# Second attention: whole projection pieces in even units in place of half pieces in every unit

## The diff under test

A piece is no longer cut in two halves over an even and an odd unit. It is issued whole in the even unit, and the odd units, which have the value products, have no piece (only the two row transposes stay in units 12 and 13). The number and shape of all matmuls, and what each engine computes, are as before. The steps of the other engines that empty `out` move one unit forward: those of the next batch's value projections from units 28 and 30 to 27 and 29, the additions of the output from 10 and 12 to 9 and 11, and, through `TAKE`, those of the six projections with the rotations and splits that follow.

```diff
--- before.py
+++ after.py
@@ -979,7 +979,7 @@
     NROT = len(ROTATED)
     COPIES = (2, 3, 3)
     FIRST_PART = 14
-    TAKE = FIRST_PART + 2
+    TAKE = FIRST_PART + 1
     with ExitStack() as ctx:
         ph = Phase(nc, ctx, "q_")
         stats6 = ph.sb("stats6", [P, ST, 6])
@@ -1277,8 +1277,8 @@
                     if not last:
                         if i in (13, 14):
                             take_turned(b + 1, i - 13, out[:, :])
-                        if i in (28, 30):
-                            take_values(b + 1, i // 2 - 14, out, NPAIR * b + NPAIR // 2)
+                        if i in (27, 29):
+                            take_values(b + 1, i // 2 - 13, out, NPAIR * b + NPAIR // 2)
                         for r in range(NPART):
                             if i == TAKE + 2 * r:
                                 take_part(b + 1, r, out[:, :])
@@ -1374,8 +1374,8 @@
             def step_of(b, i, step, first=False, last=False, tail=False):
                 U = b * NU + i
                 if not tail:
-                    if not first and i in (10, 12):
-                        add_output(b - 1, (i - 10) // 2)
+                    if not first and i in (9, 11):
+                        add_output(b - 1, (i - 9) // 2)
                     if i == 0:
                         dve.wait_ge(mask_in, 16 * (b + 1))
                         step.later(dve.tensor_scalar(mask[:, :, :], mask_raw[:, :, :], FMIN, None, ALU.max))
@@ -1491,20 +1491,18 @@
 
             def piece(b, i, first, last):
 
-                if i in (4, 5, 6, 7):
-                    k, n = i // 2, i % 2
-                    if n == 0:
-                        pe.wait_ge(v_ready, NVAL * b + k)
-                    values(k, out, range(n * DC, (n + 1) * DC))
-                if i in (8, 9, 10, 11) and not first:
-                    s, n = (i - 8) // 2, i % 2
+                if i in (4, 6):
+                    k = i // 2
+                    pe.wait_ge(v_ready, NVAL * b + k)
+                    values(k, out)
+                if i in (8, 10) and not first:
                     if i == 8:
                         pe.wait_ge(wo_in, 16)
                         pe.wait_ge(v_ready, NVAL * (b + 1))
                         pe.wait_ge(ot_copied, NG // 2 * b)
-                    if i == 10:
+                    else:
                         pe.wait_ge(x_added, ST * b - 1)
-                    output(s, range(n * NG // 4, (n + 1) * NG // 4))
+                    output((i - 8) // 2)
                 if last:
                     return
                 if i in (12, 13):
@@ -1517,22 +1515,22 @@
                         pe.wait_ge(x_added, ST * b)
                     pe.wait_ge(xn_ready, ST * (b + 1) + s + 1)
                     transposed_tile(pe, out, xns[s], t).then_inc(xtp_ready, 1)
-                if FIRST_PART <= i < FIRST_PART + 2 * NPART:
-                    r, n = (i - FIRST_PART) // 2, (i - FIRST_PART) % 2
-                    if n == 0:
-                        if r == 0:
-                            pe.wait_ge(xt_ready, ST * (b + 2))
-                            pe.wait_ge(ctx_in, 16 * (b + 2))
-                        else:
-                            pe.wait_ge(part_out, NPART * (b + 1) + r)
-                    part(b + 1, r, out, range(n * DC, (n + 1) * DC))
-                i -= FIRST_PART + 2 * NPART
-                if i in (0, 1, 2, 3):
-                    if i == 0:
+                if i % 2:
+                    return
+                r = (i - FIRST_PART) // 2
+                if 0 <= r < NPART:
+                    if r == 0:
+                        pe.wait_ge(xt_ready, ST * (b + 2))
+                        pe.wait_ge(ctx_in, 16 * (b + 2))
+                    else:
+                        pe.wait_ge(part_out, NPART * (b + 1) + r)
+                    part(b + 1, r, out)
+                if r in (NPART, NPART + 1):
+                    if r == NPART:
                         pe.wait_ge(part_out, NPART * (b + 2))
-                    if i == 2:
+                    else:
                         pe.wait_ge(v_ready, NVAL * (b + 1) + 1)
-                    values(i // 2, out, range(i % 2 * DC, (i % 2 + 1) * DC))
+                    values(r - NPART, out)
 
             def step_of(b, i, first=False, last=False, tail=False):
                 U = b * NU + i
```

## What the kernel has to compute

```python
x = x + tanh(g_xattn[1]) * xattn1(layernorm(x), mask, ctx, Wq, Wk, Wv, Wo, gate)

def xattn1(h, mask, ctx, Wq, Wk, Wv, Wo, gate):          # 32 heads of 16
    q, k, v = heads(h @ Wq), heads(h @ Wk), heads(h @ Wv)
    q, k = rope(q), rope(k)
    w = softmax(q @ k.T * 0.25 + mask)                   # self part
    a_k, a_v = heads(ctx @ Wk), heads(ctx @ Wv)
    a = tanh(gate) * softmax(q @ a_k.T * 0.25)           # context part
    return merge(w @ v + a @ a_v) @ Wo
```

## The kernel as it stood

| | |
|---|---|
| time, median of 3 | 2970.92 us (2970.4 to 2971.37) |
| the profiled execution, its own time | 2971.41 us |
| its span in the trace | 2969.7 us |
| TensorE busy over the span | 2705.7 us (91%) |
| VectorE busy | 1281.7 us (43%) |
| ScalarE busy | 1039.0 us (35%) |
| GpSimd busy | 1172.7 us (39%) |
| score matmuls of the second attention, first to last start | 1466.8 to 2360.1 us |

### One profiled run, no edit

The page is one execution under the profiler, slowest core; times in us unless marked ns, Lnnn a source line. Parts: engine busy times, 40 slices in busy tenths (PEclk is TensorE's granted clock), DMA queues, the critical chain, the costliest instruction groups (busy, mean ns, idle before and its releaser), DMA issues. The chain is left out here.

```text
span 2969.7 us, 52469 instructions
## 1 busy us (share of the span) xinstructions
PE 2705.7 (91%) x15206; PEld 1853.8 (62%) x15207; DVE 1281.7 (43%) x3890; ACT 1039.0 (35%) x3134; POOL 1172.7 (39%) x1639
## 2 busy tenths in 40 slices
PE   7899979999999999998599998999999865999997
PEld 3464437777777767776476676766766552555554
DVE  5641111121111111111377878878778743333433
ACT  1120001111111111111288877777788810112211
POOL 1125702222322323222366766757757514122222
PEclk9989999999999999999799999999999955999999
DMA  6597627777777777775815516426335008354552
GB/s 246 208 418 302 254 74 212 224 225 223 242 216 222 238 200 220 223 228 144 234 57 120 140 43 140 120 62 141 87 69 143 2 2 301 117 172 162 179 191 76
DMA packets 211789, 510.66 MB, mean 172 GB/s; under 512 B 29284, under 2 KB 72548, under 8 KB 201376
## 3 DMA queue, kind: packets, MB, share of 16 engines
q1 hardware_dynamic: 153744, 361.44, 38.1%
q0 software_dynamic: 38032, 89.79, 11.8%
q10 hardware_dynamic: 19840, 57.32, 5.6%
HBM read 330.76 MB, written 184.52 MB: 174 GB/s over the span
## 5 line engine op out<-in xcount | busy, mean ns | idle before, releaser
L1175 POOL TENSOR_SCALAR q_prob<-q_prob,q_norm 128x256 f32<-128x256 f32 x1024 | 493.5, 500 | 307.8 <-DVE q_norm L1409 307.8
L762 POOL DMA_INDIRECT rows_added<-e_eo,e_back x129 | 200.0, 1551 | 732.6 <-DVE e_eo L862 693.2
L920 PE MATMUL e_po<-e_wd,e_h 128*128 128x512 f32 (+1 forms) x774 | 343.5, 593 | 1.2 <-issue 0.7
L368 PE MATMUL q_tps<-g_ident,q_prob 128*128 128x128 f32 x2048 | 279.0, 279 | 59.3 <-POOL q_prob L1175 57.9
L905 PE MATMUL e_pg<-e_xt,e_wg 128*128 128x224 f32 (+6 forms) x1536 | 312.3, 346 | 4.8 <-DVE e_h L856 3.4
L799 ACT ACTIVATE e_sg<-e_pg 128x192 f32<-128x192 f32 (+6 forms) x192 | 66.2, 347 | 714.9 <-PE e_pg L905 526.2
L908 PE MATMUL e_pu<-e_xt,e_wu 128*128 128x224 f32 (+6 forms) x1536 | 310.3, 345 | 0.0
L368 PEld LDWEIGHTS q_tps<-g_ident,q_prob 128*128 128x128 f32 x2048 | 220.6, 141 | 125.9 <-POOL q_prob L1175 106.6
L905 PEld LDWEIGHTS e_pg<-e_xt,e_wg 128*128 128x128 f32 (+1 forms) x1536 | 268.0, 182 | 49.3 <-issue 33.7
L1300 ACT ACTIVATE q_prob<-q_masked,q_ntop 128x256 f32<-128x256 f32 x512 | 256.3, 502 | 107.1 <-DVE q_ntop L1407 106.1
L908 PEld LDWEIGHTS e_pu<-e_xt,e_wu 128*128 128x128 f32 (+1 forms) x1536 | 267.0, 182 | 14.0 <-issue 1.3
(11 more groups left out here) (250 smaller groups left out, 4053.5 us busy)
## 6 DMA issues: line engine op xcount, KB each, us to landing
e_wg<-in_w_gate SPq DMA_DIRECT2D x64, 704.0 KB, 4.3
e_wu<-in_w_up SPq DMA_DIRECT2D x64, 704.0 KB, 6.3
expert_slots<-z_zero SPq DMA_DIRECT2D x32, 1160.0 KB, 30.0
e_xs<-expert_slots ACTq DMA_DIRECT2D x63, 580.0 KB, 6.9
e_wd<-in_w_down SPq DMA_DIRECT2D x128, 256.0 KB, 8.1
q_ks<-split SPq DMA_DIRECT2D x128, 256.0 KB, 5.5
x_wgu<-in_gate_up SPq DMA_DIRECT2D x15, 2048.0 KB, 9.3
split<-q_high SPq DMA_DIRECT2D x80, 256.0 KB, 2.7
```

Of the source, the lines that this page charges most:

```text
L368: mm = pe.transpose(psum[:, c * P:(c + 1) * P], src[:, c * P:(c + 1) * P], t.ident[:, :])
L762: pool.indirect_dma_start(out=d["y"], out_offset=bass.IndirectOffsetOnAxis(ap=back[p][:, s:s + 1], axis=0), in_=eo[p][:, s, :], in_offset= ...
L920: mm = pe.matmul(po[(CT * p + s) % 2][:, :], h[p][0:m, k, s * P:(s + 1) * P], wd[p][0:m, k, :], start=(k == 0), stop=(k == NF - 1))
L1175: pool.tensor_scalar(half, half, norm[(b * NU + u) % NN][:, k:k + 1], 1.0, ALU.mult, ALU.mult).then_inc(prob_ready, 1)
```

## Expected

The prediction took TensorE to set the pace, with VectorE's copy chain taking over behind short odd units. Waits of +34 us, additions +4 and GpSimd give-back -6 made +32 us: 3003 us, range 2980 to 3025.

## On the chip

Run time went up by 1.1%.

| | before | changed |
|---|---|---|
| time, median | 2970.66 us (2963.4 to 2971.37, 4 runs) | 3001.14 us (2998.86 to 3001.53, 4 runs) |
| profiled execution, its own time | 2971.41 us | 3001.01 us |
| span in the trace | 2969.7 us | 2999.3 us |
| TensorE busy | 2705.7 us | 2702.5 us |
| scores of the second attention, first to last start | 1466.8 to 2360.1 us | 1468.1 to 2389.3 us |

The changed kernel is slower: ratio 1.0107, 95% interval 1.0089 to 1.0124. The second attention grew by 27.8 of the 29.6 us by which the span grew (921.1 against 893.3 us from first to last score). TensorE was busy for 3 us less over the whole span and the kernel took 30 us more: the time lies between its instructions. The Trainium skill, "Perfetto Trace Analysis", in the note that opens the page, calls matmul busy time a bad measure of how near a kernel is to its limit.

The account below looks back on a forecast made before the run.

Parts of the forecast that it names:

- 86 pairs: Second attention: pairs said to grow, 10 in the first batch, 12 in each of six, 4 in the last; +34 us.
- The wait of the transposes for the copy: After each short odd unit, the next transposes wait for VectorE's copy; pair about 7.75 us, 0.4 longer, +34 us in all.
- The additions of the output, +4 us: Units 9 and 11: output additions, now ahead of VectorE's masking, add about 4 us.
- waits on GpSimd, -6 us: Late in a batch: a longer pair hides waits on GpSimd, giving back some 6 us.
- The saved switches: TensorE, each pair: one switch between groups saved, second half 1.7 us for 1.82, perhaps another 0.1 at the value products.
- the way to 2950 us: VectorE's copy comes in time, pairs stay TensorE-bound, saving 0.25 us times 86; faster by over 0.2% given 0.10.

## Looking back

### Why the prediction had the right time from a wrong sum

The forecast was 3003 us and the kernel took 3001.14 (2970.66 before). The wait that it rested on was there, but sized too large. Over half of the loss, TensorE waiting for a tile that ScalarE emptied too late, was not in it, and neither was a gain of 5 us from the clock. A pair below is an even unit with the odd one behind it, from score to score, named by the even unit; the lengths are of batches 1 to 6 as far as they ran at the full clock.

**The main cause, missing from the forecast.** The change has TensorE finish the value pieces of units 4 and 6 one unit earlier than before, and moves the steps that empty the shared PSUM tile by one unit for every kind of piece but this one: ScalarE still empties these two in its steps 6 and 8 (its work for these units), behind the exponentials of the odd unit ahead of them. TensorE, whose odd units are now short, comes to the next piece about 1 us too soon. In the trace it stands for 1.07 us ahead of the value piece of unit 6 and for 0.84 us ahead of the output projection of unit 8. The pairs of units that begin there grew from 7.38 and 7.36 to 8.96 and 8.69 us. With ScalarE emptying these pieces in steps 5 and 7 they took 7.62 and 7.60 us and the kernel 2983.2 us in place of 3001.1: 18 of the 30 us. In the traces the second attention fell from 921.1 to 905.0 us by it, 17 us at one clock. The forecast read the row of a projection in the timeline and took all 86 pairs to be alike. What would have shown it is in the diff: of the four kinds of piece that became whole, three had their emptying moved by one unit, and these had not.

**The wait of the transposes for the copy: right, but too large and counted too often.** The forecast said that an odd unit with only scores, transposes and value products is shorter than VectorE's chain from the scores to its copy of the transposed probabilities, so that the next transposes wait. That is so: the copy ends 3.06 us after the odd unit's score (forecast 3.05), and the transposes follow about 0.1 us behind it. The pair of units was to grow by 0.4 us and grew by 0.25, to 7.62 (forecast 7.75). Behind the released transposes the piece came after 0.90 us, where 1.03 had been set, and from the whole piece to the next score it was 3.55, where 3.6 had been set. The profile names GpSimd's scaling as what released them, but that had ended 6.3 us earlier. With VectorE's reduction ahead of the copy cut from 0.69 to 0.17 us the pairs went back to 7.38 us, while the same cut in the kernel before left them at 7.37: VectorE's chain was what they waited for (one run of each).

**86 pairs.** A pair grows by this wait only if the odd unit ahead of it lost a half piece. Pairs 4 and 14 follow the units 3 and 13, which had none to lose; they stayed at 8.33 and 7.65 us. Pairs 26 and 28 were held up in the kernel before already (their transposes came 1.05 us behind the score, where 0.43 is usual) and did not grow, at 8.32 and 8.39 us before and 8.33 and 8.29 after. In a middle batch eight pairs carry the wait (6 to 10 and 16 to 24), not twelve: seven with about 0.25 us and pair 24 with 0.39, 2.2 us in all. Two pairs that the forecast did not count changed as well, and cancel: pair 30 grew by 0.40 us and pair 0 of the next batch shrank by 0.38. With the late emptying mended, a batch was 2.19 us longer than before (116.99 against 114.80), and the second attention about 16 us (905.0 less 893.3, and 4 more from the clock), where this term alone had been set at 34. With whole pieces from unit 14 on alone, which are two thirds of the changed pairs, a batch grew by 1.34 us of the 4.59.

**The additions of the output, +4 us, and waits on GpSimd, -6 us.** The additions cost next to nothing: in units 10 and 12, behind a unit with an addition, the transposes came 0.73 to 0.74 us behind the score, and 0.71 in units without. The give-back late in a batch came, in another form: pairs 26 and 28 did not grow by the 0.4 us that the forecast gave to each, which over seven batches is about 6 us. Pair 24, also late in the batch, grew by 0.39 us.

**The clock, not in the forecast.** The kernel before lost 5 us of its second attention in four stretches of 3.4 us in which TensorE's granted clock was at 1.2 GHz; with the change these did not occur, and the loss came out smaller by as much. Whether the change is what removed them was not tried. The mean granted clock over a run was 0.957 to 0.958 in the four runs of the changed kernel and 0.953 to 0.956 in 14 runs of the kernel before, so the profiled runs are no exception.

**The saved switches, and the way to 2950 us.** Whole pieces save nothing on TensorE. From piece to next score a half takes 1.82 us and a whole one 3.55, 0.09 less than two halves; but value products directly behind transposes start 1.02 us after these, where a piece starts after 0.93, and the 0.09 are gone. With the wait for the copy taken away the pair is 7.38 us, and 7.37 with halves. So the way to 2950 us, a saving of 0.25 us in every pair, was not there: in these pairs the best that whole pieces allow is no change.

That the sum came out 2 us from the measured time is chance. Its terms, +32 us, measured about 16 in place of it. A stall of 17 us that was not seen came on top, and the clock took 5 us off: 28 us in the second attention, and about 2 outside it.

What stays open: why the clock fell in the kernel before, why pair 30 grew and pair 0 shrank, and why pair 24 grew by more than the others. The division of what is left after the emptying is moved was read from the lengths of the pairs, and only pairs 16 to 22 were tried by themselves.

### What to carry to other kernels

When a piece of work moves to another slot of a software pipeline, list every step on every engine that empties, fills or frees its buffer, and check that each moved with it; here one of four did not, and it cost as much as the wait that had been looked for (17 and 16 us). Look also at the unit that the work leaves: a unit made shorter than the chain of another engine that the next unit needs gains nothing, and what was taken out of it is paid in full where it was put. A total that fits is no proof of a sum; compare the lengths of the units one by one, before and after, and look at the granted clock of each batch before taking a mean: over all batches the mean of pair 12 fell with the change, from 7.16 to 6.65 us, and at the full clock alone it rose, from 6.57 to 6.65.

### What the hardware showed beside this

Some small VectorE instructions stretch when they meet a two-input GpSimd instruction. A `tensor_scalar` on 128x4 that takes 0.17 us elsewhere took 0.88, and a `tensor_tensor` of 0.15 us took 1.31; both ended with the GpSimd instruction beside them. A reciprocal of the same size, inside one of these GpSimd instructions, took its usual 0.17. From the changed kernel's timeline:

```profile
1793.68 1.31 DVE L1409 TENSOR_TENSOR q_norm<-q_share,q_head_gate 128x4 f32<-128x4 f32 x1
1793.70 1.27 POOL L1155 TENSOR_TENSOR q_straight<-q_raw,q_rope 128x512 f32<-128x512 f32 x1
...
1797.00 1.28 POOL L1161 TENSOR_TENSOR q_turned<-q_turned,q_rope 128x512 f32<-128x512 f32 x1
...
1797.22 0.17 DVE L1404 RECIPROCAL q_share<-q_total 128x4 f32<-128x4 f32 x1
...
1797.42 0.88 DVE L1407 TENSOR_SCALAR q_ntop<-q_top 128x4 f32<-128x4 f32 x1
...
1799.07 1.06 PE L368 MATMUL q_tps<-g_ident,q_prob 128*128 128x128 f32 x8 [0.87 <-POOL q_prob L1175]
```

The upper two end at 1794.99 and 1794.97; the `tensor_scalar` and the GpSimd instruction beside it at 1798.30 and 1798.28. Both VectorE instructions lie in the chain to the copy, so late in a batch the copy comes later and the transposes wait longer for it: in unit 26 0.87 us in place of 0.21. The Trainium skill, "GPSIMD Engine Reference", Specifications, says that GpSimd shares its SBUF interfaces with VectorE, which contend where VectorE's instruction has two SBUF inputs or runs in a two-port mode. The rows agree for the `tensor_tensor`, which has two inputs and took 1.31 us; the `tensor_scalar` has one, and no row says in which mode it ran. No run here moved GpSimd's work by itself.
